# Two-layer delta-rule and retention model on one core: setup merged into the preparation, first segment loaded there, second layer's weights made in its own block, four service points per batch

### Which function is being tuned?

```python
xn = _layernorm(x)
# layer 0, attention: a gated delta rule, one state [8, 8] per head
lam = sigmoid(lam_logit); eta = tanh(eta_raw)
static_out = xn @ W.T
k = q = rmsnorm(xn per head) * k_norm_w
def step(S, inp):                      # 512 steps, one after the other
    S = S * lam
    err = v_t - einsum('bhk,bhkv->bhv', k_t, S)     # v = -static_out
    S = S + beta * (k_t[..., :, None] * err[..., None, :])
    o_t = einsum('bhk,bhkv->bhv', q_t, S)
attn = layernorm(static_out + o) * o_norm_w + o_norm_b
# layer 0, feed-forward: ternary weights, 128 -> 512 -> 512 -> 512 -> 128
h = silu(xn @ w1.T * s1) * (xn @ w2.T * s2)
h = gelu(h @ h1.T * t1); h = gelu(h @ h2.T * t2); ffn = h @ w3.T * s3
x = x + attn + ffn
# layer 1: causal linear attention with decay gamma ** position, and a linear layer
xn = _layernorm(x)
q, k, v = xn @ Wq.T + bq, xn @ Wk.T + bk, xn @ Wv.T + bv
out = x + ((q k^T * causal * decay) v) @ Wo.T + bo + xn @ W.T + b + (xn @ V_r) @ C.T
```

### What was edited?

`setup` is gone. Its constants, the weights of layer 0 and the head factors are made inside the block of `prepare`: the first weight groups (four transposes on TensorE, the upper part by ScalarE, the lower part by VectorE) ahead of the walk, the rest one to a sequence; the largest lower part is taken by one reduction at the end. After each sequence's stores its share of the recurrence's first segment is loaded, and at the end the feed-forward's first input. Layer 1's weights, decay and biases are made at the head of `second_layer`. In the third block ScalarE has four points to a slot instead of two, and GpSimd's layouts stand at other slots. The walk is written out instead of a hardware loop.

```diff
         c = constants(nc, ctx)
-        setup(nc, io, c)
         prepare(nc, io, scr, c)
...
+                load(Sequence(None, 0))
+                sp.dma_start(nat_ws[:, :], io["L0_attn_W"]).then_inc(ws_in, 16)
+                for dst, src in small:
+                    sp.dma_start(dst, src).then_inc(small_in, 16)
+                load(Sequence(None, 1))
+                sp.wait_ge(zeroed, 1)
+                for dst, src in scales:
+                    sp.dma_start(dst, src).then_inc(scales_in, 16)
+                load(Sequence(None, 2))
+                for off in range(B):
+                    if off + 3 < B:
+                        load(Sequence(None, off + 3))
                     store(Sequence(None, off))
-
+                    if off > 0:
+                        first_segment(Sequence(None, off - 1))
+                    for dst, src in second_ins[2 * off:2 * off + 2]:
+                        sp.dma_start(dst, src).then_inc(later_in, 16)
...
+                act.wait_ge(small_in, SMALL)
+                act.activation(work[:, 0:1], par[:, 0:1], ACT.Exp, scale=-1.0)
...
+                walk(-2, -1, step)
+                act.wait_ge(ws_tr, 1)
+                act.activation(c.ws_t[:, :], ps_t[:, 0:P], ACT.Copy).then_inc(ws_ok, 1)
+                upper(0)
+                upper(1)
+                walk(-1, 0, step)
+                for g in range(2, EARLY):
+                    upper(g)
+                for k in range(B):
+                    walk(k, k + 1, step)
+                    if EARLY + k < NG - 1:
+                        upper(EARLY + k)
...
+                walk(-2, -1, step)
+                head_factors()
+                lower(0)
+                lower(1)
+                walk(-1, 0, step)
+                for g in range(2, EARLY):
+                    lower(g)
+                for k in range(B):
+                    walk(k, k + 1, step)
+                    if EARLY + k < NG - 1:
+                        lower(EARLY + k)
+                    elif EARLY + k == NG - 1:
+                        last_weight()
+                whether_lower()
...
+                def weights(g):
+                    pe.wait_ge(mat_in[of_mat[g]], 16)
+                    if len(free) <= g < EARLY:
+                        pe.wait_ge(lo_done, g - len(free) + 1)
+                    if g >= EARLY:
+                        pe.wait_ge(fac_ok, g - EARLY + 2)
+                    for n, square in enumerate(groups[g]):
+                        ins = nc.tensor.transpose(bank_of(g)[:, n, :], square, c.ident[:, :])
+                    ins.then_inc(tr_done, 1)
...
-    POINTS = 2 * (SLOTS + 2)
+    EACH = 4
+    POINTS = EACH * (SLOTS + 2)
...
-                load_x(Slot(0))
-                load_xt(Slot(0))
-                load(0, 0)
                 load(1, 1)
...
-                        if ((seg - 1) * SEGPH + 2) * POINTS // NPH // 2 == n:
+                        if ((seg - 1) * SEGPH + 1) * POINTS // NPH // EACH == n:
                             lay_p(seg)
                             lay_k(seg)
...
                     silu(s, 3)
                     factor(s, 3)
+                    serve(n, 1)
                     for j in range(1, NB):
                         gate_upper(s, j)
                     if not last:
                         input_upper(s.back(-1))
                     if not (first or second):
                         result(s.back(2))
-                    serve(n, 1)
+                    serve(n, 2)
                     if not first:
                         for o in range(NB):
                             last_hidden(s.back(1), o)
+                    serve(n, 3)
                     for o in range(NB):
                         hidden(s, o)
```

`EARLY` is 6 and there are 11 groups (`NG`). VectorE's part at the head of `second_layer`:

```diff
+                dve.memset(dec_t[:, 0:1], 1.0)
+                dve.memset(ones[:, :], 1.0).then_inc(ones_ok, 1)
+                dve.wait_ge(ones_ok, 1)
+                dve.tensor_tensor_scan(dec_t[:, 1:L], c.gamma[:, :].to_broadcast([P, L - 1]), ones[:, 0:L - 1], 1.0,
+                                       ALU.mult, ALU.mult).then_inc(dec_ready, 1)
+                dve.tensor_tensor(c.biases[:, 3, :], c.biases[:, 3, :], c.biases[:, 4, :], ALU.add).then_inc(shifted, 1)
+                dve.wait_ge(shifted, 1)
+                dve.wait_ge(weff, 2)
...
                 for k in range(B + 3):
                     at(k - 2, scores, 0)
```

More of the change, by code:

```diff
@@ L64, in constants @@
     c.ws_t = sb("ws_t", [P, P])
-    c.w_second = sb("w_second", [P, 4 * P])
-    c.wo_t = sb("wo_t", [P, P])
+    c.squares = sb("squares", [P, 5, P])
+    c.rank = sb("rank", [P, 2, RANK])
+    c.biases = sb("biases", [P, 5, P])
+    c.gamma = sb("gamma", [P, 1])
     c.s1 = sb("s1", [P, NB])
@@ L347 @@
+    c.first_p = sb("first_p", [P, G, DH, SEG])
+    c.first_k = sb("first_k", [P, G, DH, SEG])
+    c.first_r = sb("first_r", [P, DH, G, SEG])
+    c.first_x = sb("first_x", [P, L])
+    c.first_xt = sb("first_xt", [P, NT, P])
+    return c
 class Sequence:
@@ L436, in prepare @@
                                         two_sems("st_p"))
+        nat12 = sb("nat12", [P, 2, NB, P])
+        nath = sb("nath", [P, 2, NB, HID])
+        nat3, nat_ws = sb("nat3", [P, HID]), sb("nat_ws", [P, P])
+        par, work = sb("par", [P, 3]), sb("work", [P, 16])
+        ones, o_bias, o_hi, s3 = sb("ones", [P, P]), sb("o_bias", [P, P]), sb("o_hi", [2 * ROW, P], F32R), sb("s3", [P, P])
+        peak, ftmp = sb("peak", [P, 1]), sb("ftmp", [1, 2])
+        const_done, pool_chain, vec, zeroed = sem("const"), sem("pool_chain"), sem("vec"), sem("zeroed")
@@ new lines, in prepare @@
+        mat_in = [sem(f"mat_in{i}") for i in range(5)]
+        small_in, scales_in, later_in, ws_in = sem("small_in"), sem("scales_in"), sem("later_in"), sem("ws_in")
+        ws_tr, ws_ok, exps, factors_ok = sem("ws_tr"), sem("ws_ok"), sem("exps"), sem("factors_ok")
+        tr_done, hi_done, lo_done, w3_done = sem("tr"), sem("hi"), sem("lo"), sem("w3")
+        peak_done, peak_tr = sem("peak_done"), sem("peak_tr")
+        first_in = sem("first_in")
+        mats = [(nat12[:, 0, :, :], io["L0_ffn_w1_w"].rearrange("(o p) i -> p o i", p=P)),
+                (nat12[:, 1, :, :], io["L0_ffn_w2_w"].rearrange("(o p) i -> p o i", p=P)),
+                (nath[:, 0, :, :], io["L0_ffn_h1_w"].rearrange("(o p) i -> p o i", p=P)),
+                (nath[:, 1, :, :], io["L0_ffn_h2_w"].rearrange("(o p) i -> p o i", p=P)),
+                (nat3[:, :], io["L0_ffn_w3_w"])]
@@ new lines, in prepare, with bank_of @@
+        groups = [[nat12[:, w, j, :] for j in range(NB)] for w in range(2)]
+        groups += [[nath[:, w, o, i * P:(i + 1) * P] for o in range(NB)] for w in range(2) for i in range(NB)]
+        groups += [[nat3[:, i * P:(i + 1) * P] for i in range(NB)]]
+        of_mat = [0, 1] + [2] * NB + [3] * NB + [4]
+        NG = len(groups)
+        EARLY = 6
+        free = [ps_f[:, :, :]] + [ps_n[:, d, :].rearrange("p (n k) -> p n k", n=NB) for d in range(BLK - 1)]
+        def bank_of(g):
+            return free[g % len(free)] if g < EARLY else free[0]
@@ new lines, in prepare @@
+        small = [(par[:, n:n + 1], io[name].unsqueeze(1).to_broadcast([H, DH]))
+                 for n, name in enumerate(("L0_attn_lam_logit", "L0_attn_eta_raw"))]
+        small += [(par[:, 2:3], io["L0_attn_lam_logit"].unsqueeze(0).to_broadcast([BG, H])),
+                  (c.knw[:, :], io["L0_attn_k_norm_w"].unsqueeze(0).to_broadcast([H, DH]))]
+        SMALL = 16 * len(small)
+        scales = [(dst[:, :], io[name].rearrange("(o p) -> p o", p=P))
+                  for dst, name in ((c.s1, "L0_ffn_w1_s"), (c.s2, "L0_ffn_w2_s"), (c.t1, "L0_ffn_h1_s"), (c.t2, "L0_ffn_h2_s"))]
@@ new lines, in prepare @@
+        scales += [(s3[:, :], io["L0_ffn_w3_s"].partition_broadcast(P))]
+        scales += [(o_bias[row:row + 1, :], io["L0_attn_o_norm_b"].unsqueeze(0)) for row in (0, ROW)]
+        SCALES = 16 * len(scales)
+        second_ins = [(c.squares[:, n, :], io[name])
+                 for n, name in enumerate(("L1_attn_Wq", "L1_attn_Wk", "L1_attn_Wv", "L1_attn_Wo", "L1_ffn_W"))]
+        second_ins += [(c.rank[:, 0, :], io["L1_ffn_V_r"]), (c.rank[:, 1, :], io["L1_ffn_C"])]
+        second_ins += [(c.biases[:, n, :], io[name].partition_broadcast(P))
+                  for n, name in enumerate(("L1_attn_bq", "L1_attn_bk", "L1_attn_bv", "L1_attn_bo", "L1_ffn_b"))]
@@ L458, in sweep, with walk @@
             eng.tensor_tensor(after, after, tmp[:, 0:rest, :, :], ALU.add).then_inc(step, 1)
-        def walk(engine, step):
-            def outside(k):
+        def walk(first, last, step):
+            for k in range(first, last):
                 step(*[Sequence(None, k + d) if 0 <= k + d < B else None for d in range(3)])
-            for k in (-2, -1):
-                outside(k)
-            with engine.Fori(0, B // 2 - 1) as turn:
-                for k in (0, 1):
-                    step(*[Sequence(turn, k + d) for d in range(3)])
-            for k in (B - 2, B - 1):
```

(163 more changed lines are left out.)

303 lines of the change are left out of this document (63 added, 240 removed).

### What did one profiled run look like?

The page is one execution under the profiler, slowest core; times in us unless marked ns, Lnnn a source line. Parts: engine busy times, 40 slices in busy tenths (PEclk is TensorE's granted clock), DMA queues, the critical chain, the costliest instruction groups (busy, mean ns, idle before and its releaser), DMA issues. The chain is left out here.

```text
span 927.6 us, 13037 instructions
## 1 busy us (share of the span) xinstructions
PE 770.5 (83%) x3486; PEld 537.9 (58%) x3486; DVE 784.9 (85%) x1560; ACT 543.6 (59%) x1048; POOL 608.8 (66%) x556
## 2 busy tenths in 40 slices
PE   5378888449999999999999999930489999999997
PEld 3134433127777777877777787830256566665655
DVE  5578888459999999998789998995299999999996
ACT  3277788356788877777878788610344444444431
POOL 1057788656867777786687777400588888787873
PEclk9999999758999999999999999975599999999999
DMA  6035555570331515133141050202302122121101
GB/s 161 25 137 201 195 204 192 183 124 13 65 72 34 125 34 108 51 76 82 34 83 55 20 124 23 69 11 65 95 33 84 54 67 71 56 81 46 57 12 35
DMA packets 134517, 75.57 MB, mean 81 GB/s; under 512 B 73290, under 2 KB 116940, under 8 KB 134476
## 3 DMA queue, kind: packets, MB, share of 16 engines
q1 hardware_dynamic: 132268, 73.37, 28.6%
q10 hardware_dynamic: 2208, 1.74, 0.6%
HBM read 41.53 MB, written 33.55 MB: 81 GB/s over the span
## 5 line engine op out<-in xcount | busy, mean ns | idle before, releaser
L959 POOL TENSOR_TENSOR f_hl<-f_h,f_hh 128x512 fp32r<-128x512 f32 x64 | 82.9, 1297 | 89.7 <-ACT f_hh L1079 89.5
L1357 POOL TENSOR_TENSOR l_kv<-l_qkv 128x1024 f32<-128x1024 f32 x64 | 124.7, 1950 | 9.9 <-ACT l_qkv L1410 7.0
L1151 PE MATMUL f_ps<-f_gh,w_hi 128*128 128x512 f32 x256 | 103.8, 406 | 4.7 <-POOL f_gl L959 4.7
L934 DVE TENSOR_TENSOR r_pg<-r_rec,r_pt 128x512 f32<-128x512 f32 x128 | 88.6, 692 | 22.2 <-ACT r_kb L1044 13.5
L1151 PE MATMUL f_ps<-f_hh,w_hi 128*128 128x512 f32 x256 | 103.7, 405 | 0.4 <-ACT f_b L1068 0.4
L940 DVE TENSOR_REDUCE r_rec<-r_pg 128x64 f32<-128x576 f32 x128 | 97.4, 761 | 7.2
L967 POOL TENSOR_TENSOR f_g<-f_a,f_b 128x512 f32<-128x512 f32 x64 | 81.7, 1288 | 18.8 <-ACT f_b L1068 18.8
L943 DVE TENSOR_TENSOR r_kw<-r_rec,r_kb 128x512 f32<-128x512 f32 x128 | 88.5, 691 | 4.5
L948 DVE TENSOR_REDUCE r_gain<-r_kw 128x128 f32<-128x512 f32 x128 | 87.8, 686 | 4.4
L1151 PE MATMUL f_ps<-f_xh,w_hi 128*128 128x512 f32 x128 | 55.0, 430 | 40.6 <-POOL f_xl L959 21.1
L959 POOL TENSOR_TENSOR f_gl<-f_g,f_gh 128x512 fp32r<-128x512 f32 x64 | 82.3, 1298 | 3.4 <-ACT f_gh L1074 3.4
(11 more groups left out here) (186 smaller groups left out, 1967.4 us busy)
## 6 DMA issues: line engine op xcount, KB each, us to landing
p_x<-in_L_attn_x_dram SPq DMA_DIRECT2D x16, 256.0 KB, 3.1
scratch_xnT<-p_xnT SPq DMA_DIRECT2D x16, 256.0 KB, 3.0
scratch_K<-p_kout SPq DMA_DIRECT2D x16, 256.0 KB, 2.9
scratch_fac<-p_fac SPq DMA_DIRECT2D x16, 256.0 KB, 2.0
scratch_R<-p_rr SPq DMA_DIRECT2D x16, 256.0 KB, 2.0
scratch_P<-p_pp SPq DMA_DIRECT2D x16, 256.0 KB, 2.1
f_x<-scratch_xnT SPq DMA_DIRECT2D x16, 256.0 KB, 2.8
f_xt<-in_L_attn_x_dram SPq DMA_DIRECT2D x16, 256.0 KB, 3.0
```

Of the source, the lines that this page charges most:

```text
L934: dve.tensor_tensor(pg[q][:, at, :, :, 0:DH].rearrange("p (v g) i k -> p v g i k", g=G), by_head(state[q]), of_tokens(tok_p[u], t), ALU.mu ...
L959: pool.tensor_tensor(lower, full, upper.bitcast(F32), ALU.subtract).then_inc(done, 1)
L1151: nc.tensor.matmul(bank, c.w_hi[:, weights[k], :], upper[k], start=k == 0, stop=False)
L1357: pool.tensor_tensor(dst, k, v, ALU.mult).then_inc(kv_ok, 1)
```

### What were the times without the change?

| what | value |
|---|---|
| time, median of three runs | 930.26 us (929.89 to 933.53) |
| time of the profiled execution, and its span | 929.63 us, 927.6 us |
| setup, until the first load of `prepare` | 0 to 37.93 us |
| `prepare`, until the first load of the third block | to 180.30 us |
| first and last VectorE instruction of the recurrence blocks | 194.05 us, 639.64 us |
| the feed-forward network's last result is copied | 613.40 us |
| first load of `second_layer` | 644.91 us |
| VectorE's largest-value reduction over 128x512 in setup (L286) | 0.68 us each |
| busy: TensorE, VectorE, ScalarE, GpSimd | 83%, 85%, 59%, 66% of the span |

### What did the forecast say?

It took VectorE to set the preparation's steps (7.8 us each) and the recurrence (128 blocks of 3.37 us, 431 us). Sum: 930.3 - 15 - 9 + 2.5 = 909 us, 8 times in 10 between 900 and 919 us.

### Faster or slower?

New time over old: 0.976, so faster.

The changed kernel takes 908.94 us (907.73 to 909.32, four runs) against 930.55 us before (four runs beside it): ratio 0.976, 95% interval 0.974 to 0.978. The span of the profiled execution went from 927.6 to 907.4 us.

A forecast was written before the change was run, and what follows sets the result against it.

The forecast's parts named there:

- The first products come 21 us earlier, near 31 us.: Preparation's start: merged, the first load starts near 0.8 us, with the same 14.5 us behind it, lengthened; products near 31 us.
- The wait for the head factors' small loads: Ahead of the preparation's first products: waiting for the head factors was put at about 5 us.
- The factors' chain and the first six weight groups: Ahead of the first products: the head factors' chain on VectorE and six weight groups, about 9 us.
- Each of the five groups inside a step costs 2.8 us, 14 us together.: Preparation steps: five weight groups stand between solving one sequence and the next's products, 2.8 us each, 14 us back.
- The reduction over all lower parts and the flag end the block, near 177 us.: Preparation's end: reduction of about 5.5 us, then the flag, on VectorE; block ends near 177 us instead of 180.3.
- The recurrence begins 2 us into its block, near 179 us, 15 us gained.: Third block's start: the six transfers already lie loaded, so the recurrence begins near 179 us, 15 us gained in all.
- The recurrence keeps 6 us of waiting, 9 us gained.: Inside the recurrence: four points halve the saves' lateness, feed-forward slots still fall behind; 6 us of waiting stay, 9 gained.
- The second layer's weights delay its first statistics by 2.5 us.: Fourth block's head: weights move in front of the first statistics; VectorE ends that chain about 2.5 us later.
- The slower course that was named beside the forecast: Small loads near 25 us, 5 us a step, full 9 us second-layer chain: about 936 us; slower by over 0.5%: 0.03.

### Why was the prediction right about the time, and where its steps failed?

The main cause of the gain is that VectorE's recurrence, which alone decides how long the third block lasts, starts 14.7 us earlier (194.05 to 179.33 us) and then runs 7.8 us shorter (445.59 to 437.83 us); the second layer takes 2.6 us more, of which the runs show about 1.2 us to be the change's. Three parts of the change carry the gain, none of them alone:

- **Four service points.** With two points put back in the changed kernel it took 916.71 us, with the four points alone in the old kernel 921.45 us instead of 928.98: 7.8 and 7.5 us. So what they gain does not depend on the rest of the change. What the four points shorten is VectorE's wait at the feed-forward network's engines: 8.1 us for ScalarE to save a finished phase and 3.2 us for GpSimd's layout of the keys became 3.9 us and nothing. With only GpSimd's layouts moved, the old kernel kept its time (930.04 us): the 3.2 us of waiting for a layout turned into waiting for a save.
- **The first segment loaded during the preparation.** With these loads put back to the head of the third block the kernel took 915.98 us, 7.0 us more, and the recurrence began 13.76 us after the block did, instead of 2.57 us. Of these 11.2 us the small loads take 3.45 back: without them the block began at 173.31 us instead of 176.76, since they lengthen the preparation's steps by about 1.3 us and the queue at its end, told of below. So the recurrence began 7.7 us earlier for them; it also ran 1.1 us longer than with the late loads (437.83 against 436.70 us), for a reason that no run isolates, which leaves 6.6 us in the traces beside the 7.0 us of the medians. The Trainium skill, "DMA: Bandwidth & Descriptors", section "Rules for kernel authors", advises to issue a DMA early, compute, and wait for it late; this trace agrees, with 7.0 us net.
- **Setup merged into the preparation.** It was not undone by itself. Its share is read from the kernel with the late loads: its third block began at 173.31 us, that of the kernel before at 180.30 us, 7.0 us. This share holds all that was changed ahead of that block, the walk written out and the second layer's weights moved away among it.

Step by step, each first as it was forecast:

- *The first products come 21 us earlier, near 31 us.* They came 20.0 us earlier, at 32.43 us. The forecast's own terms (first load at 0.8 us, 14.5 us as before, 5 us of waiting, 9 us of factors and weight groups) add up to 29.3 us, not to 31. The two terms inside were off in opposite ways. The wait for the head factors' small loads was put at 5 us and is about 10: the root of the variance was taken 15.0 us after the first load's issue, before the change 5.1 us (43.00 - 37.93). The factors' chain and the first six weight groups, put at 9 us, took about 7. What makes loads of 0.5 KB issued by 4.5 us land only at 14.1 us was not isolated: 2.75 MB of weights were under way on ScalarE's queue, and on SyncE's own queue a 256 KB load and four loads of scales followed right behind them, the last two of which took until 15.00 us to be issued.
- *Each of the five groups inside a step costs 2.8 us, 14 us together.* From the first products to the last, 11.1 us were lost, 8.3 us of them by the groups: with all groups made ahead of the walk this stretch took 119.29 us, with five inside the steps 127.58, and before the change 116.53. The mechanism is there: VectorE idles 1.86 us between solving and the lower part, behind TensorE's transposes and ScalarE's copy. The size was too large: 1.6 us a group on the mean, and 1.9 to 2.0 us at full granted clock. The other 2.8 us had no term in the forecast. The small loads between the steps are about 1.3 us of it; some steps ran at a lower granted clock, before the change two of fifteen, with all groups ahead three of the first five.
- *The reduction over all lower parts and the flag end the block, near 177 us.* This step failed, though the block ended at 176.76 us. The reduction took 5.48 us, about the 5.5 us forecast (ten times the 0.68 us of one tile would be 6.8). Without it the distance from the preparation's last store to the first load of the third block was 7.83 us, with it 7.85. After that store SyncE issues eight loads in a row, five of which do not belong to the last sequence, 0.43 to 0.60 us each, and the last must land. The prediction had not followed SyncE's queue to its end; the reduction is hidden behind it.
- *The recurrence begins 2 us into its block, near 179 us, 15 us gained.* 2.57 us, 179.33 us, 14.7 us.
- *The recurrence keeps 6 us of waiting, 9 us gained.* It keeps 6.5 us (437.83 us less 128 x 3.37), of which the waits for saves are 3.9; 7.8 us were gained. With the four points alone in the old kernel it took 436.66 us, 8.9 us gained. It was right to take the latest point of the feed-forward slots rather than to add up the waits: adding them would have said 11.3.
- *The second layer's weights delay its first statistics by 2.5 us.* This step failed. The first statistics come 0.6 us later in their block: the chain of the weights overlaps with the block's first loads, on which GpSimd starts only 5.3 us into it. That the block takes 2.6 us more is near the forecast by luck. With the weights made there, the first product of queries and sums came 29.1 to 29.2 us into the block in five kernels, without them 27.7 to 28.4 us in three, about 1.2 us. What follows took 254.2 to 256.1 us and 254.8 to 256.5 us, so that two kernels whose second layer was not touched at all, one with the four points alone and one with GpSimd's layouts alone, took 2.2 and 1.5 us more in it than the kernel before. What moves the long part is open.

So the sum of 909 us met 908.94 us in part by luck. The groups in the steps were priced 5.7 us too high, and 2.8 us of other losses there were left out; the first products were put 1.4 us too early; VectorE was done at 174.6 us, 2 us ahead of the forecast, and SyncE's queue, which the forecast had not priced, took these 2 us back. The recurrence gained 1.2 us less than forecast. And half of the second layer's 2.6 us is not the work of its weights. The slower course that was named beside the forecast did not come: the small loads landed at 14.1 us and not near 25, a group cost 1.6 to 2.0 us and not 5, and the second layer's chain delayed it by about 1 us and not 9.

### What carries over to other kernels?

Where one engine meets another at fixed places of that one's program, ask how late the latest meeting is, not how much each wait costs: here removing one wait only fed the next (8.1 and 3.2 us became 11.2 us), and twice as many meetings left 3.9 us. Follow a block's end on every queue, the DMA issuer's too: a few loads placed behind the last store can hide a reduction. One-time work squeezed into a pipelined loop costs the chain of its engines in each step (1.6 us here), and the same work done in a row ahead of the loop only the slowest engine's time (0.7 us). And before a difference of a few microseconds in one block is put down to an edit, look at the same block in kernels that leave it alone: here the untouched second layer differed by 2.2 us from one kernel to another.

### What did the runs show of the hardware?

- Four loads of 512 bytes, issued on SyncE's queue between 1.83 and 4.52 us, released their waiter at 14.12 us, while the 64 KB load issued just ahead of them released TensorE at 5.19 us.
- At the end of the preparation SyncE's issue of a 32 KB load onto 16 partitions lasted 0.55 to 0.60 us, that of a whole 256 KB store 0.32 to 0.59 us. Eight loads in a row held the queue for 4.8 us (169.28 to 174.10 us), and the block ended 2.7 us after the last of them was issued.
- Before the change thirteen of the fifteen steps of the preparation took 6.9 to 7.7 us at full granted clock; in the other two, of 8.75 and 9.05 us, the mean granted clock of TensorE was 0.80 and 0.81, a part of each step at the 1.2 GHz level.
